# Phase 1 of a fused patch-attention and deformable-convolution kernel on eight cores: x is loaded into four buffers in turn instead of three

### What does this kernel compute?

```python
# layer 0: only the last 32 x 32 patch of each image changes
def ftest_decision(patch):          # patch against the whole image, by an F test of 8 channels
    y1 = conv1x1(patch, Wf, bf); m1, v1 = mean and variance over the patch
    ...                             # m2, v2: the same over the whole image
    return counts * 2 >= m1.size
def run_patch(patch):
    for _ in range(4):
        stopped = stopped | ftest_decision(patch)
        patch = jnp.where(stopped, patch, attn(patch))
# layer 1
xd = relu(group_norm(conv1x1(x, w1), g1, b1))      # 128 -> 32 channels
out1 = deform_conv(xd, conv3x3(xd, w_off), w_def)
out = relu(group_norm(conv1x1(out1 + xd, w3), g3, b3)) + x
```

### Which lines change?

`RING` becomes 4. The tile `xr` grows by one slot of 4 x 960 numbers per partition, and there are four semaphores `x_loaded` instead of three. Four loads are issued at the start, and load s waits for the end of step s - 4. Nothing else is edited.

```diff
--- before.py
+++ after.py
@@ -139,7 +139,7 @@
     with ExitStack() as ctx:
         sb = lambda n, s, d=F32: ctx.enter_context(nc.sbuf_tensor(n, s, d))
         sem = lambda n: ctx.enter_context(nc.semaphore(n))
-        RING = 3
+        RING = 4
         SROWS = STEP_ROWS
         STEPS = QROWS // SROWS
         STEP = (PIX - PPIX) // STEPS
```

### What does the profiler show before the change?

How to read it: one execution, slowest core, us unless ns; L and a number is a source line. 1 busy time by engine, 2 the same in 40 slices (tenths; PEclk the granted TensorE clock), 3 DMA queues, 4 the chain that set the end, 5 groups by cost and what they waited for, 6 DMA issues and landing times. The chain is left out here.

```text
span 581.9 us, 19085 instructions; the slowest of 8 cores (572.3 to 581.9 us)
## 1 busy us (share of the span) xinstructions
PE 410.5 (71%) x8469; PEld 288.2 (50%) x8520; DVE 316.6 (54%) x584; ACT 210.7 (36%) x426; POOL 129.4 (22%) x132
## 2 busy tenths in 40 slices
PE   0749799977351786976986986985995997599400
PEld 0224344432210255755765775775774776478400
DVE  0227376754650963772791791791792784372171
ACT  1302222221131543542642652652652564352161
POOL 5200003000011341340350350350350351120000
PEclk9997778786565587996996996996996998989955
DMA  8996998973026503054033033034036002000048
GB/s 231 321 322 206 325 279 264 318 245 90 1 56 154 85 7 80 5 110 81 3 74 80 5 75 80 3 74 81 3 63 128 3 13 63 2 4 3 3 99 191
DMA packets 62039, 61.52 MB, mean 106 GB/s; under 512 B 34256, under 2 KB 49680, under 8 KB 61440
## 3 DMA queue, kind: packets, MB, share of 16 engines
q1 hardware_dynamic: 61056, 57.08, 38.3%
q0 software_dynamic: 464, 2.79, 1.4%
q10 hardware_dynamic: 432, 0.37, 0.3%
HBM read 51.33 MB, written 6.46 MB: 99 GB/s over the span
## 5 line engine op out<-in xcount | busy, mean ns | idle before, releaser
L1061 PE MATMUL ps_v<-planes,xT 32*32 32x252 f32 (+5 forms) x5376 | 128.4, 312 | 0.0
L893 POOL TENSOR_SCALAR hatp<-hat 128x512 f32<-128x512 f32 x72 | 74.9, 1040 | 230.8 <-DVE hat L1091 212.5
L1061 PEld LDWEIGHTS ps_v<-planes,xT 32*32 32x32 f32 x5376 | 99.4, 107 | 30.9 <-issue 9.3
L1091 DVE TENSOR_SCALAR hat<-away 128x512 f32<-128x512 f32 x72 | 36.8, 511 | 126.3 <-ACT away L941 126.3
L941 ACT ACTIVATE away<-ps_d 128x512 f32<-128x512 f32 x72 | 43.3, 602 | 143.0 <-remote 142.8
L1035 PEld LDWEIGHTS ps_sum<-vs,wbd 128*128 128x128 f32 x576 | 87.6, 212 | 8.3 <-issue 2.1
L1025 PE MATMUL ps_y<-pyd,sel 128*128 128x512 bf16 x72 | 30.9, 429 | 82.4 <-DMA pyd<-cuts 65.0
L1035 PE MATMUL ps_sum<-vs,wbd 128*128 128x140 f32 (+2 forms) x576 | 87.0, 307 | 0.0
L1107 DVE SCALAR_TENSOR_TENSOR planes<-ydown,hat 128x512 f32<-128x512 f32 x72 | 64.8, 901 | 0.8 <-ACT ady L947 0.6
L1101 DVE SCALAR_TENSOR_TENSOR planes<-ady,hat 128x512 f32<-128x512 f32 x72 | 57.6, 800 | 0.0
L1099 DVE SCALAR_TENSOR_TENSOR planes<-ydown,hatp 128x512 f32<-128x512 f32 x72 | 49.2, 683 | 11.5 <-POOL hatp L893 11.5
(11 more groups left out here) (213 smaller groups left out, 451.6 us busy)
## 6 DMA issues: line engine op xcount, KB each, us to landing
xr<-in_x SPq DMA_DIRECT2D x16, 1920.0 KB, 12.5
shifted<-xd_padded SPq DMA_DIRECT2D x21, 320.0 KB, 4.7
xres<-in_xown SPq DMA_DIRECT2D x16, 256.0 KB, 4.2
out<-h_all SPq DMA_DIRECT2D x32, 128.0 KB, 2.4
xw<-xd_padded SPq DMA_DIRECT2D x28, 80.0 KB, 2.5
xd_padded<-xres SPq DMA_DIRECT2D x4, 520.0 KB, 7.2
others<-in_patches SPq DMA_DIRECT2D x1, 1536.0 KB, 16.3
h_all<-in_sel POOLq DMA_DIRECT2D x1, 1152.0 KB, 16.4
```

The costliest lines, as they stand in the source:

```text
L893: in_turn(nc.gpsimd.tensor_scalar(hatp[:, s % 2, :], hat[:, s % 2, :], -1.0, 1.0, ALU.mult, ALU.mult), hatp_ready, s + 1)
L1061: mm = nc.tensor.matmul(out[IC * quad:IC * quad + IC], xT[part, t % 2, at + r * WINDOW:at + (r + 1) * WINDOW], moving, start=(r == i0 + ky ...
```

### How long did it take before?

| | us |
|---|---|
| median of 3 runs (lowest, highest) | 584.32 (583.63, 587.26) |
| the profiled execution, its own time | 583.71 |
| its span, slowest core (core 6) | 581.9 |
| spans of the eight cores | 572.3 to 581.9 |
| TensorE busy, share of the span | 410.5, 71% |
| loads of x (L276), each 1920 KB | 16, median 12.5 us from issue to landing |

### What was predicted before the run?

Phase 1 on core 6 was taken as bound by TensorE's waits, mostly for instruction fetches behind DMA loads. Terms -0.5 + 2.4 - 4.8 = -2.9, called -3 us, gave 581.3 us; range for 8 in 10, 577.5 to 585.5 us.

### Faster or slower?

The kernel now needs 1.0% less time.

The changed kernel took 578.53 us (median of 4 runs, 576.77 to 579.90) against 583.98 us before (4 runs, 582.84 to 587.26). The ratio is 0.9896, 95% interval 0.9846 to 0.9945. In a later comparison it ran once more beside three buffers: 581.74 us (12 runs) against 585.20 us (35 runs), ratio 0.9950, interval 0.9924 to 0.9975. So the change makes the kernel faster; by 1.0% in the first comparison and by 0.5%, about 3 us, in the longer and narrower one. Ratios leave out executions in which one die was disturbed, and medians hold them, so the two can differ.

What follows compares the result with a forecast made beforehand.

Steps and rivals of the forecast that it cites:

- Where the time would come from: Phase 1 on core 6: earlier loads and strips shorten TensorE's instruction-fetch waits, about -3 us in sum; chance 45%.
- The wait at L414: Layer 3, after the logits, 127.75 to 133.5 us: 5.77 us falls to 1.0 us, so -4.8 us (-5.8 to -2).
- The removed load wait: Core 6, before step 11: TensorE's 0.47 us wait for a load goes; the one before step 1 stays.
- Loads 6 us apart, load 15 landing at 122 us: Phase 1: load 12 starts at about 98 us, and four loads of 6 us end at 122 us.
- The logits of layer 3: At 122 to 125 us, load 15 and the strips now meet the fetch: +2.4 us (0 to +3.5).
- Layer 2: Logits at 96 to 98 us, steps 8 to 10: -0.5 us, load 11's wait included (-1.0 to +2.5).
- The clock: Rival: granted clock from 131 to 138 us recovers from 0.52, another 1.6 us gained, 579.7 us; chance 9%.
- The slowest core: Core 6 sets the time; its span falls 3 us to 578.9 us, and core 0 must gain at least 0.3 us.
- only the load wait: Rival: issue waits have another cause or move with the chain; gain 0.47 us, 583.8 us; chance 19%.
- The slower one: Rival: fetches meet more traffic, L414's wait shrinks only 2 us, logits waits appear in full: +4 us, 588.3 us; chance 8%.
- Faster by 1%: Rival: load 15 and strips through before 122 us, no waits in logits or L414, clock back: -7.9 us, 576.4 us; chance 11%.
- Load 3 in the queue at the start: Rival of no effect: load 3 takes engine share, load 1 lands up to 3 us later, 584.3 us; chance 8%.

Runs made afterwards that it cites:

- the held loads: Four buffers, but loads 12 to 15 wait for TensorE as they do with three: 583.18 us, ratio to three buffers 0.9989 (0.9941 to 1.0036).
- the idle load: Four buffers plus one unused load of 1920 KB on ScalarE's queue behind the copy of step 12: 586.28 us, median of 6 runs, no ratio.
- the shifted programs: Small matmul calls put in front: 24 on three buffers, 584.51 us, ratio 1.0012; 24, 36, 48, 56 on four buffers, 581.78, 583.84, 579.86, 580.62 us.
- late strips: Four buffers, with the strips behind load 15 held until the copy of step 13 is done: 578.66 us, ratio to three buffers 0.9874 (0.9820 to 0.9928).

### Why was the prediction right or wrong, point by point?

*Where the time would come from*: right. The forecast was 3 us; the two comparisons gave 5.5 and 2.9 us, the first of them 0.3 us below the forecast's own range (578.8 to 583). The wait at L414 was expected to fall by 4.8 us and fell by 4.4 on core 6; in the mean of the cores from 3.6 to 0.3 us (0.4 in the second profile). That it hung on loads which nobody waits for is shown by the held loads and the idle load, and the fetch behind it by the shifted programs and the packets. The prediction counts 128 instructions in each half of the logits; the trace has 128 matmuls and as many weight loads.

*The removed load wait*, 0.47 us: gone, and with the last loads held no core but three waited for a load after step 1, without a gain that can be measured.

*Loads 6 us apart, load 15 landing at 122 us*: it landed at 124.3 us. Loads 3 to 11 landed 6.1 us apart on core 6 (47.9 to 96.8 us), but load 12 only at 105.7 us, 8.9 us behind load 11, and the three after it 6.2 us apart on average. That was without effect, as L414's wait came after 128 us.

*The logits of layer 3*, +2.4 us: they cost 1.46 us on core 6 where 0.2 had been, so +1.3 us; in the mean of the cores 1.6 us before and 2.4 after, +0.8. Too large by 1 us. (The middle of 1.2 and 3.7 less the 0.2 is 2.25 and not 2.4, which leaves the sum at -3.) The two bounds also mixed the clocks: core 2, with its 3.7 us, was one of the two cores at 1.00, which waited 3.7 and 2.7 us there, and those at 0.81 at most 2.1 us; after the change it was 2.3 to 3.6 us against 1.5 to 2.1. So where more clock was granted, the wait here was longer. And traffic of load 15 and the strips, the reason I gave, is only part of it: core 0 with late strips waited 2.2 us with the DMA engines going idle. Its packet started at 120.9 us, 0.3 us before the wait, took 0.93 us and ended 1.5 us before TensorE went on, so a fetch has a length of its own.

*Layer 2*, -0.5 us: steps 8 to 10 took 11.4 us on core 6 where they had taken 11.5, so -0.1; in the mean of the cores it was 11.3 where it had been 11.0. A wait of 1.4 us came up in the logits on core 6 and cost nothing there, since VectorE's scaling of probT, beside GpSimd's copies, ended at 101.7 us where it had ended at 102.3.

*The clock*: this is the step that failed in size. I left its 1.6 us out of the sum. On core 6 the stretch from 131 to 138 us ran at 0.81 instead of 0.52, and the wait in the logits did not call for the same again. The terms with their measured sizes, -0.1 + 1.3 - 4.4, make -3.2 us; with the estimate of 1.6 for the clock, -4.8 us, and phase 1 ended 5.5 us earlier, so 0.7 us stay without an account. It was not core 6 alone. In the stretch from step 11 to step 15 the granted clock was at half (below 0.65) for 7.6 us before, in the mean of the eight cores, and for 2.9 and 4.7 us in the two profiles of four buffers; it was 7.2 us with the last loads held and 8.0 us with the idle load. The Trainium skill, "TensorE: Matmul & The Clock Gate", section "HAM oscillation — how this bites in real kernels", has it that waits for loads between short groups of matmuls send the clock back to half. The core 6 trace agrees for issue waits: half the clock behind the wait of 5.8 us, none of it behind two waits of 1.4 and 1.5 us. But the length of a wait does not decide it. My doubt, that the new wait in the logits could call for the same price, came true on the seven other cores of the first profile, after waits of 1.7 to 3.6 us. Core 0, whose wait had ended at 123.1 us:

```profile
124.00:126.00 2.00, 2.00 (x54) 0.88 (x45) 1.00 (x6) 0.29 (x2) 0.00 (x0) 0.50 0.60 98
```

On core 7 before, 2.87 us had not called for it.

*The slowest core*: I argued from core 6 and it gained 7.0 us, of which 5.5 in phase 1. The time fell by less, as cores 0 and 1 became the last. In the first comparison cores 4 and 5 had the granted clock of 1.00 in phase 1 instead of 0.81, and in the second they hadn't; the mean end of phase 1 was 149.3 us in the one and 152.8 us in the other, against 155.0. The cores not at 1.00, among which the last one was in all three profiles, ended phase 1 4.5 us earlier in the first comparison and 2.3 us in the second (156.3 to 151.9 and 154.0), so part of the means' difference is luck with the clock and part is not. Why a core gets the one or the other I can't tell, and so the difference between 1.0% and 0.5% stays open beyond the two intervals, which overlap.

*The rivals*: only the load wait is refuted by the held loads. The slower one, in which fetches meet more traffic, is there in its small form, the waits in layers 2 and 3, and the wait at L414 returns only when a load lies where L414 is (the held loads and the idle load). Faster by 1% came within reach in the first comparison through the clock and not through the logits. Load 3 in the queue at the start delayed load 1 by at most some tenths: the wait before step 1 is 2.54 us after 2.12.

### What carries over to other kernels?

A buffer more can pay without any engine having waited for the data: it moves traffic, and what paid here was that a stretch with many short matmuls met idle DMA engines. When a profile puts a wait of several us in the middle of a row of equal instructions down to "issue", look at the instruction queue and at the DMA share there, and number the instructions: waits at equal distances in the count, each of which ends a fixed time behind a packet of the instruction queue, are fetches. Then ask which transfer lies over that stretch and whether it can go earlier, and look for its landing, not its issue. And compare cores at the same granted clock: here the cores at 1.00 ended phase 1 about 5 us before the others, which is as much as the change moved.

### What did the runs show that I had not expected?

With the DMA engines going idle (share 0.42, then 0.03) an issue wait in the logits of 2.2 us was left, so fast rows of short matmuls outrun the fetch by themselves. All issue waits over 0.9 us before the copy of step 15 lie at borders of 128 matmuls with their weight loads, and in the three kernels in which I compared them with the packets TensorE goes on 1.2 to 1.6 us after the end of one of 16384 bytes. And a load of 1920 KB that nobody uses, 6 us long, brought the stretch from step 11 to step 15 back to the length that it has with three buffers (29.8 against 29.6 us).
